# A decoder layer with routed experts: new order of work in the first batch, at the batch boundaries and around the scatters

### What does this kernel compute?

```python
# attention: 16 heads of 32, 4 key/value heads, rotary embedding, causal
h = ln(x)
Q, K, V = rope(h @ wq + bq), rope(h @ wk + bk), h @ wv + bv
attn = softmax(mask(Q @ K.T) / sqrt(32)) @ V
x = x + attn @ wo + bo
# a sigmoid term from the context
x = x + 0.6 * sigmoid(ctx @ Wi + (ctx @ Wj).T + b) + 0.4 * ln(x)
# feed forward: 8 experts (512 -> 352 -> 512), best 2 per token, and one shared expert
h = ln(x)
p = softmax(h @ gate.T); w, idx = top_k(p, 2); w = w / w.sum()
moe = sum_e cw[:, e] * ((silu(h @ w1g[e]) * (h @ w1u[e])) @ w2[e])
shared = (silu(h @ sw1.T) * (h @ sw2.T)) @ sw3.T
out = x + moe + shared
```

### What does the change do?

- First batch: DVE instead of ACT casts the projection weights, after the layer norm's numbers; the low part is formed in two steps. The four transposes use banks 0 to 3. ACT issues half of the copies into the stacks. The output weights' low part is formed by POOL, from weights that ACT scaled. The first expert weights are loaded after the first negated maxima have landed.
- Boundaries: `output` takes a part (4 of 12 matmuls). Products 0 and 1 follow projection chunks 3 and 4 on PE, product 2 stands before the row scores, product 3 among the first six of them.
- POOL's subtractions for expert weights are cut in 8 and 4 pieces.
- POOL's wait for the store of the last rows moves from before the ids to before the first gather, after the scatters.
- The weight pieces' places change in the tables, and SP issues the last two after the wait for the scatters, each behind four `load_meta`.

```diff
...
-BESIDE_OUT = [range(0, 5), range(5, 11), range(11, 14), range(14, LEAD)]
+BESIDE_OUT = (range(0), range(0, 3), range(3, 6), range(6, LEAD))
...
-EARLY_UNIT = {11: 6, 13: 9}
-LATE_UNIT = {5: 0, 6: 1, 7: 2, 8: 3, 9: 4, 10: 5, 11: 7, 12: 8, 13: 10, 14: 11}
+EARLY_UNIT = {6: 1, 11: 7}
+LATE_UNIT = {5: 0, 6: 2, 7: 3, 8: 4, 9: 5, 10: 6, 11: 8, 12: 9, 13: 10, 14: 11}
...
+LOW_CUTS = (8, 4)
...
+        def xt_bank(b, t):
+            return t if b == 0 else XT_BANK[t]
...
+        def load_keys(eng, c):
+            k_hi, k_lo = qk_hi[32 * c:32 * c + 32, 4, :], qk_lo[32 * c:32 * c + 32, 4, :]
+            for at, src in ((0, k_hi), (32, k_hi), (64, k_lo)):
+                eng.dma_start(Kst[at:at + 32, c, :], src).then_inc(kst_in, 16)
+        def load_queries(eng, g, r):
+            q_hi, q_lo = qk_hi[32 * r:32 * r + 32, g:g + 2, :], qk_lo[32 * r:32 * r + 32, g:g + 2, :]
+            for at, src in ((0, q_hi), (32, q_lo), (64, q_hi)):
+                eng.dma_start(Qst[at:at + 32, REP * g + r:REP * (g + 2):REP, :], src).then_inc(qst_in[g // 2], 16)
...
-                for c in range(KVH):
-                    k_hi, k_lo = qk_hi[32 * c:32 * c + 32, 4, :], qk_lo[32 * c:32 * c + 32, 4, :]
-                    for at, src in ((0, k_hi), (32, k_hi), (64, k_lo)):
-                        sp.dma_start(Kst[at:at + 32, c, :], src).then_inc(kst_in, 16)
+                share = 2 if b == 0 else 1
+                for c in range(KVH // share):
+                    load_keys(sp, c)
...
-                    for r in range(REP):
-                        q_hi, q_lo = qk_hi[32 * r:32 * r + 32, g:g + 2, :], qk_lo[32 * r:32 * r + 32, g:g + 2, :]
-                        for at, src in ((0, q_hi), (32, q_lo), (64, q_hi)):
-                            sp.dma_start(Qst[at:at + 32, REP * g + r:REP * (g + 2):REP, :], src)\
-                                .then_inc(qst_in[g // 2], 16)
+                    for r in range(REP // share):
+                        load_queries(sp, g, r)
...
-            for u in range(3, n_units):
+            for u in range(3, n_units - 2):
...
-            for i in range(META_SEMS):
-                load_meta(i)
+            for half in range(2):
+                for i in range(META_SEMS // 2):
+                    load_meta(half * (META_SEMS // 2) + i)
+                load_piece(n_units - 2 + half)
...
-                pool.tensor_tensor(w_cols(s * WN, dst + n, n), stage[:, o:o + n], w_cols(s * WN, dst, n),
-                                   ALU.subtract).then_inc(wlo_ok, 1)
+                for at in range(0, n, n // LOW_CUTS[h]):
+                    ins = pool.tensor_tensor(w_cols(s * WN, dst + n + at, n // LOW_CUTS[h]),
+                                             stage[:, o + at:o + at + n // LOW_CUTS[h]],
+                                             w_cols(s * WN, dst + at, n // LOW_CUTS[h]), ALU.subtract)
+                ins.then_inc(wlo_ok, 1)
...
-            pool.wait_ge(wqkv_ok, 1)
-            for part in range(2):
-                pool.wait_ge(qst_in[part], 16 * 3 * REP)
+            pool.wait_ge(wo_hi_ok, 2)
+            pool.tensor_tensor(wo_lo, wo_stage, wo_hi, ALU.subtract).then_inc(wo_ok, 1)
+            pool.wait_ge(wqkv_ok, 2)
+            pool.wait_ge(nm_in, 32)
...
-            pool.wait_ge(st_out, stored(B - 1) + 16 * (NT + 1))
...
+            pool.wait_ge(st_out, stored(B - 1) + 16 * (NT + 1))
...
-                a.activation(xhi[:, :, t * P:(t + 1) * P], ps[:, XT_BANK[t], :].rearrange("p (k t) -> p k t", k=KC),
+                a.activation(xhi[:, :, t * P:(t + 1) * P], ps[:, xt_bank(b, t), :].rearrange("p (k t) -> p k t", k=KC),
...
+            def first_rope():
+                for k in range(5):
+                    a.wait_ge(rot_ok, k + 1)
+                    a.activation(qk_hi[:, CHUNK[k], :], t1[:, k % 2, :], ACT.Copy).then_inc(rhi_ok, 1)
+                    if k == 1:
+                        a.wait_ge(rope_ok, 1)
+                        for c in range(KVH // 2, KVH):
+                            load_keys(a, c)
+                    if k >= 3:
+                        a.wait_ge(rope_ok, 2 * k - 3)
+                        for r in range(REP // 2, REP):
+                            load_queries(a, 2 * (k - 3), r)
...
-            a.wait_ge(wqkv_in, 48)
-            a.activation(wqkv_hi[:, :, 0:D], wstage[:, :, 0:D], ACT.Copy, scale=WSCALE)
-            a.activation(wqkv_hi[:, :, D:NQKV], wstage[:, :, D:NQKV], ACT.Copy, scale=WSCALE).then_inc(wqkv_hi_ok, 1)
...
-            rope(0)
+            first_rope()
...
+            a.wait_ge(wo_hi_ok, 1)
+            a.activation(wo_stage, wo_stage, ACT.Copy, scale=WSCALE).then_inc(wo_hi_ok, 1)
...
-                                    ps[:, XT_BANK[t], :].rearrange("p (k t) -> p k t", k=KC),
+                                    ps[:, xt_bank(b, t), :].rearrange("p (k t) -> p k t", k=KC),
...
+            v.wait_ge(wqkv_in, 48)
+            v.tensor_scalar(wqkv_hi.rearrange("p k n -> p (k n)"), stage[:, 0:KC * NQKV], WSCALE, None, ALU.mult)\
+                .then_inc(wqkv_hi_ok, 1)
...
-            v.scalar_tensor_tensor(out=wqkv_lo.rearrange("p k n -> p (k n)"), in0=stage[:, 0:KC * NQKV], scalar=WSCALE,
-                                   in1=wqkv_hi.rearrange("p k n -> p (k n)"), op0=ALU.mult,
-                                   op1=ALU.subtract).then_inc(wqkv_ok, 1)
+            for lo, hi in ((D, NQKV), (0, D)):
+                v.scalar_tensor_tensor(out=wqkv_lo[:, :, lo:hi], in0=wstage[:, :, lo:hi], scalar=WSCALE,
+                                       in1=wqkv_hi[:, :, lo:hi], op0=ALU.mult, op1=ALU.subtract).then_inc(wqkv_ok, 1)
...
-            v.wait_ge(wo_hi_ok, 1)
-            v.scalar_tensor_tensor(out=wo_lo, in0=wo_stage, scalar=WSCALE, in1=wo_hi, op0=ALU.mult,
-                                   op1=ALU.subtract).then_inc(wo_ok, 1)
...
+                        if k >= 3 and k < 5:
+                            add_output(b, k - 3)
...
-                for t in range(NT):
-                    add_output(b, t)
-                    if not has(b, 1) and t == 1:
-                        for k in range(NT):
-                            low_rows(b - 1, k)
-                    if has(b, 1):
-                        for i in BESIDE_OUT[t]:
+                if has(b, 1):
+                    add_output(b, 2)
+                    for part in range(3):
+                        for i in BESIDE_OUT[part]:
...
+                    add_output(b, 3)
+                    for i in BESIDE_OUT[3]:
+                        row_maxima(b + 1, i)
+                else:
+                    for t in range(NT):
+                        add_output(b, t)
+                        if t == 1:
+                            for k in range(NT):
+                                low_rows(b - 1, k)
...
             def transpose_x(b, t):
...
-                if t == 0:
+                if b >= 1 and t == 0:
...
-                elif t == 1:
+                elif b >= 1 and t == 1:
...
-                else:
+                elif b >= 1:
...
-                    ins = pe.transpose(ps[:, XT_BANK[t], k * P:(k + 1) * P], xb[:, t, k * P:(k + 1) * P], ident[:, :])
+                    ins = pe.transpose(ps[:, xt_bank(b, t), k * P:(k + 1) * P], xb[:, t, k * P:(k + 1) * P], ident[:, :])
...
-                        if static(b) and b == 0 and k == 0 and wpart is wqkv_lo:
-                            pe.wait_ge(wqkv_ok, 1)
+                        if static(b) and b == 0 and k <= 1 and wpart is wqkv_lo:
+                            pe.wait_ge(wqkv_ok, k + 1)
...
+                    if b >= 1 and k >= 3:
+                        for part in range(3):
+                            output(b - 1, k - 3, part)
...
-            def output(b, t):
-                if t == 0:
+            def output(b, t, part):
+                if t == 0 and part == 0:
...
-                n = 0
-                for opart, wpart in ((oT_hi, wo_hi), (oT_hi, wo_lo), (oT_lo, wo_hi)):
-                    for c in range(KC):
-                        ins = pe.matmul(ps[:, t, :], opart[:, c, t * P:(t + 1) * P], wpart[:, c, :],
-                                        start=(n == 0), stop=(n == 3 * KC - 1))
-                        n += 1
-                ins.then_inc(op_ps, 1)
+                opart, wpart = ((oT_hi, wo_hi), (oT_hi, wo_lo), (oT_lo, wo_hi))[part]
+                for c in range(KC):
+                    ins = pe.matmul(ps[:, t, :], opart[:, c, t * P:(t + 1) * P], wpart[:, c, :],
+                                    start=(part == 0 and c == 0), stop=(part == 2 and c == KC - 1))
+                if part == 2:
+                    ins.then_inc(op_ps, 1)
...
-                for t in range(NT):
-                    output(b, t)
-                    if has(b, 1):
-                        for i in BESIDE_OUT[t]:
+                if has(b, 1):
+                    for part in range(3):
+                        output(b, 2, part)
+                    for part in range(3):
```

(8 more changed lines are left out.)

### Where does the old version spend its time?

One profiled execution on the slowest core, in us unless ns is written; L12 is line 12 of the kernel. 1 busy time (PEld: TensorE's weight loads), 2 busy tenths in 40 slices (PEclk: granted clock), 3 DMA queues, 4 the chain that ended last, 5 costly groups with the idle time before them and its releaser, 6 DMA issues.

```text
span 799.3 us, 13847 instructions
## 1 busy us (share of the span) xinstructions
PE 675.0 (84%) x4632; PEld 357.9 (45%) x4633; DVE 442.1 (55%) x986; ACT 321.5 (40%) x490; POOL 320.3 (40%) x376
## 2 busy tenths in 40 slices
PE   1858998799877898777987699698999999999993
PEld 1323444344343333433344365354556666666561
DVE  4866848489887898875888857352111111111110
ACT  4113573255535674444656454352222222222221
POOL 2001441525405344052545618855444544545422
PEclk9966999899989999898989999999999999999997
DMA  7233034600545106348317579998989888899843
GB/s 244 71 84 145 2 107 99 178 2 3 177 104 154 55 15 148 84 138 204 76 41 191 171 189 84 152 187 157 165 122 138 131 128 147 120 139 136 124 60 40
DMA packets 110435, 94.15 MB, mean 118 GB/s; under 512 B 70768, under 2 KB 85104, under 8 KB 110384
## 3 DMA queue, kind: packets, MB, share of 16 engines
q1 hardware_dynamic: 93328, 51.24, 30.2%
q0 software_dynamic: 17056, 42.25, 27.7%
HBM read 43.31 MB, written 23.53 MB: 84 GB/s over the span
## 4 chain that ended last, share of the span: by engine, by line
PE 49%; DVE 23%; POOL 7%; issue 6%; DMA 5%; SPq 4%; ACT 4%; ACTq 0%; DVEq 0%; POOLq 0%
PE ps L1713 19%; PE ps L1734 10%; DVE W L1149 8%; PE ps L1656 5%; POOL metad L755 4%; PE ps L1612 4%; PE ps L1589 3%; PE ps L1626 2%; PE ps L1724 2%; SPq L515 2%; DVE arena L1118 2%; DVE arena L1127 1%; DVE arena L1115 1%; DMA W<-arena 1%; PE ps L1533 1%
## 5 line engine op out<-in xcount | busy, mean ns | idle before, releaser
L1713 PE MATMUL ps<-W,arena 128*128 (+1 forms) x1032 | 161.2, 313 | 5.0 <-issue 4.7
L1149 DVE TENSOR_REDUCE W<-ps 128x1 f32<-128x384 f32 (+3 forms) x176 | 106.6, 636 | 35.8 <-PE ps L1591 34.5
L1713 PEld LDWEIGHTS ps<-W,arena 128*128 128x128 f16 x1032 | 100.4, 97 | 56.4 <-issue 7.6
L1734 PE MATMUL ps<-W,arena 128*128 (+3 forms) x495 | 118.0, 383 | 7.7 <-DVE arena L1443 7.6
L682 POOL TENSOR_SCALAR_AFFINE_SELECT W<-W 128x256 f32<-128x256 f32 x128 | 54.0, 429 | 131.1 <-ACT W L890 129.9
L1438 DVE SCALAR_TENSOR_TENSOR arena<-ps,arena 128x352 f32<-128x352 f32 x55 | 28.8, 524 | 140.3 <-ACT arena L1016 135.4
L890 ACT ACTIVATE W<-ps 128x1024 f32<-128x1024 f32 (+3 forms) x128 | 83.1, 704 | 45.9 <-PE ps L1626 45.2
L1589 PE MATMUL ps<-arena,W 96*128 96x128 f16 (+3 forms) x256 | 70.2, 334 | 27.2 <-DVE W L1149 13.7
L1612 PE MATMUL ps<-W 128*32 128x128 f32 (+3 forms) x1024 | 82.7, 441 | 9.4 <-DVE arena L1163 5.6
L696 POOL TENSOR_TENSOR W<-stage,W 128x2816 f16<-128x2816 f32 (+1 forms) x10 | 43.5, 4350 | 86.1 <-ACT stage L934 86.0
L1443 DVE TENSOR_TENSOR arena<-ps,arena 128x384 f16<-128x384 f32 x55 | 30.6, 557 | 83.7 <-ACT arena L1009 83.6
(11 more groups left out here) (169 smaller groups left out, 896.0 us busy)
## 6 DMA issues: line engine op xcount, KB each, us to landing
stage<-in_w POOLq DMA_DIRECT2D x6, 1408.0 KB, 7.0
W<-W SPq DMA_DIRECT2D x96, 64.0 KB, 2.0
W<-in_x SPq DMA_DIRECT2D x5, 1024.0 KB, 5.7
stage<-in_w POOLq DMA_DIRECT2D x6, 768.0 KB, 6.3
out<-arena SPq DMA_DIRECT2D x17, 256.0 KB, 2.0
stage<-in_w SPq DMA_DIRECT2D x6, 704.0 KB, 8.2
out<-arena POOLq DMA_DIRECT2D x16, 256.0 KB, 7.6
arena<-in_x SPq DMA_DIRECT2D x3, 1024.0 KB, 5.8
```

Source lines behind the costliest of these rows:

```text
L1149: v.tensor_reduce(m[:, g, t, h:h + n], ps[:, 7 - i % 2, 0:n * w].rearrange("p (h w) -> p h w", h=n), AX.X, ALU.max).then_inc(m_ok, 1)
L1713: ins = pe.matmul(ps[:, 1 + 2 * k + g, 0:FF], src[:, xpart + c, :], w_cols(off, part * W1N + c * 2 * FF + g * FF, FF), start=(n == 0), sto ...
L1734: ins = pe.matmul(ps[:, DN_BANK[k], :], left[0:r, k, c, :], w_cols(off, 2 * W1N + part * W2N + c * D, D, r), start=(n == 0), stop=(n == 8))
```

### What were the times without the change?

| what | value |
|---|---|
| time, median of 3 runs | 800.91 us (799.89 to 804.48) |
| profiled execution, own time | 801.11 us |
| span in the profile | 799.3 us |
| PE busy | 675.0 us (84%) |
| DVE busy | 442.1 us (55%) |
| ACT busy | 321.5 us (40%) |
| POOL busy | 320.3 us (40%) |
| chain that ended last | PE 49%, DVE 23%, POOL 7%, issue 6%, DMA 5% |

### Faster or slower?

New time over old: 0.9883, so faster.

| what | before | changed |
|---|---|---|
| median | 805.06 us (20 runs) | 795.97 us (20 runs) |
| profiled execution, own time | 801.11 us | 791.7 us |
| span in the profile | 799.3 us | 789.9 us |

The ratio is 0.9883 (95% interval 0.986 to 0.9906): about 9 us faster, where 25 us were forecast. The medians of both kernels come from more runs than the 800.91 us known at the prediction.

A forecast was written before the change was run, and what follows sets the result against it. The path was taken to run through batch 0's start, row scores and maxima alternating between PE and DVE, then PE's expert tiles. Gains of 10, 12 and 4 us gave 800.9 - 26 = about 775; predicted 776 us, range 763 to 793.

The forecast's parts named there:

- The start: Batch 0 up to attention: rotation about 4.5 us earlier, row scores some 3 us further, negated maxima about 3 us less; about 10 us.
- The boundaries: Three batch boundaries: two of four output products move into PE's gaps between projection chunks; 12 us gained in all.
- 4 us for each boundary, 12 in all: Gain counted at three boundaries from moving two output products, with DVE paying two additions of 0.7 us at each.
- the pieces of POOL's subtraction change nothing on the path: POOL's expert-weight subtractions, cut in pieces: claimed to have no effect on the path.
- The routing: Step into the routed tiles: scatters can start 5 to 7 us earlier; counted as 4 us gained.
- the price of the last two weight pieces: Pieces following the scatters on SP may hold ACT at tiles 13 and 14, so routing was counted at 4 us.
- The strongest way to slower: Late pieces stall shared tiles by 15 us, moved products delay rotations, maxima still wait: about 806 us; chance of slower 0.06.

### Why was the prediction too high?

The forecast was 776 us, 25 us faster, as a sum of three terms: 10 us for the start, 12 us for the three batch boundaries, 4 us for the routing. Measured were 796 us, about 9 us faster. The direction was right, two of the terms were not.

**The main cause of what was measured is the new first batch.** Put alone into the old kernel it makes it 10.1 us faster (ratio 0.9874); the whole change has 0.9883. What the rest of the change gains and loses cancels, within the 4 us or so that these intervals leave open.

**The start: right in its sum, in part by luck.** The forecast said that the first rotation begins 4.5 us earlier, the row scores another 3 us, and that attention gains 3 us more, because the negated maxima land sooner once the expert weights are held back. The rotation came 5.3 us earlier, the row scores another 3.7 us, but attention only 0.9 us more: 9.9 us in all. The landing did leave the path. But the change also moved the subtraction of the output weights to POOL; while it ran, DVE's negation of the maxima took 2.80 us instead of 0.34 us and PE stood for 2.76 us. The first two parts were a little larger than forecast and nearly made up for it. What each part of the new first batch gives alone was not run. The copies' 36 DMA issues are split between SP and ACT, and an issue takes 0.6 to 0.7 us of the engine that makes it: this trace shows six issues on SP in 3.80 us beside six on ACT in 4.05 us, where SP alone took 8.73 us for twelve. By the Trainium skill, page "DMA: Bandwidth & Descriptors", section "Issuing engines are not separate DMA queues", initiating on several engines saves only the sequencer's time; the trace agrees that this time is saved.

**The boundaries: mis-sized, 12 us forecast, about 5 us measured** (with the output products put back between the row scores the ratio is 0.9949, and 0.9883 with them moved). The step that failed is "4 us for each boundary, 12 in all". In the traces of the kernel before and after, each boundary got only 2.2 to 3.0 us shorter, 8.2 us in all, and the step also took an earlier start of attention for an equally earlier end. Attention of batch 1 did start earlier, by 4.4 us against the run with the products put back, but PE ran its first ten microseconds at a granted clock of 0.50 to 0.56 of the full 2.4 GHz (44 matmuls), where that run had 1.00 (86 matmuls), and the next projection began at the same time in both (199.59 and 199.90 us). Attention 2 gave back 2.0 of 3.4 us in the same way. Attention 3 began at a clock of 0.55 too, but gave nothing back; why is not shown, and so the half clock is the likely reason for what the others gave back, not a proven one.

What stands in the way at the end of each boundary is POOL's weight subtraction, which holds DVE's small negation for 3.04 us and so PE for 3.38 us at the first one. With the products put back DVE was held too (2.90 us at the second boundary), but PE had a product to run, stood 1.76 us, and was back at a clock of 1.00 when attention began. So the moved products are missing where they had filled PE's wait. That this wait causes the half clock is read from the traces; no run took the wait alone away. That "the pieces of POOL's subtraction change nothing on the path" stays undecided: with whole subtractions the ratio was 0.9859, with an interval that holds 0.9883, DVE was held for 2.38 to 2.72 us, and the clock in the first ten microseconds of the three attentions was 0.66, 0.59 and 0.55.

**The routing: wrong sign, 4 us of gain forecast, 7.2 us lost between the first shared and the first routed tile** (125.4 us before, 132.6 us after). The failed step is the price of the last two weight pieces: the forecast named them as holding ACT at tiles 13 and 14 and took one to three microseconds off for it. SP issued them only behind the landing of the scatters and four reads of the table each; ACT waited 9.77 and 5.73 us, and PE reached tile 15 10.3 us later than its pace. This order alone in the old kernel costs 7.2 us (ratio 1.0089). The early scatters were also valued by their start instead of their end: the first half starts 4.7 us earlier relative to the shared tiles, but the second half then waits 5.59 us for its own placement, which comes with shared tile 9, and the last scatter is issued 105.1 us after the first shared tile, where it was 103.0 us before. Taking the early start away costs 4.6 us (0.994).

**Two limits stand side by side.** With the two pieces put back ahead of the scatters, the changed kernel had 0.9875 and 0.9857 in two runs, no resolved gain. The stretch was as short as before the change (125.7 and 126.9 us), but PE waited 6.81 and 4.33 us at the first routed tile, because the last scatter, its landing, the read of the table, the gather and the transposition come one after the other, and it restarted at a lowered clock (6.24 and 5.16 us for a product of 3.75 us). With a quarter of the scatters left out as well, the pause was gone and the ratio 0.978. The new first batch alone met this second limit too: with the old routing PE stood for 9.68 us and the stretch grew to 130.9 us, because the rows came later relative to the shared tiles (the last scatter 104.9 us after the first of them, against 103.0 us before; the rest of the delay is not explained). So the 7.2 us are not the pieces' alone: the pieces were the nearer of two limits a few microseconds apart. That leaving out scatters with the pieces still late gains nothing was not run.

**The strongest way to slower,** late pieces that stall the shared tiles by 15 us, happened to two thirds (10.3 us). It was not enough to make the kernel slower, because the start and the boundaries had brought a lead of 16.6 us to the first shared tile.

### What carries over to other kernels?

A lead is worth what of it reaches the next stage: compare the start of each stage in both traces, not the length of a wait that was removed. When work is moved behind a wait to make room, price it by when that wait ends: two loads put behind the scatters cost 7 us, although SP issued nothing for 15.8 us before. When work is taken out of a wait to shorten a path, ask what the engine then does in this wait: without the output products PE went into attention at half clock. And where a stage has two inputs that arrive within a few microseconds of each other, relieving one shows nothing; both have to be moved.

### What did the runs show of the hardware?

- A small DVE operation that meets a run of POOL subtractions can wait for the whole run: 3.04 us over four pieces of 0.88 us, against 2.38 us with one whole subtraction. Later in the same run other small operations took about 0.78 us each (434.9 to 438.9 us), as long as single pieces of POOL's run beside them, so cutting helps at times, and not reliably. The Trainium skill, page "SBUF — State Buffer", section "Who interferes with whom", says that whichever of DVE and GpSimd issues first gets the shared port pair for its whole instruction and the other blocks. The trace agrees for the whole subtraction, with which the negation ended; with the pieces, the wait outlasted single instructions.
- The granted clock was 0.50 to 0.56 in the first ten microseconds of attention 1 when PE had stood 3.38 us shortly before and then had only short row scores; in the run with the output products between them it was 1.00.
- Times of one kernel spread more here than the effects of some parts: 789.59 to 801.75 us over 20 runs of the changed kernel, so that 2 us stay undecided in four to six runs.
